# A pre-norm transformer block on eight cores: the engines' calls in another order, weight pieces contiguous in memory, the tail in single chunks

## The diff under test

The lists of calls of TensorE, ScalarE, VectorE and GpSimd are put in another order. The scores of steps 2 and 3 stand ahead of pair 4's projection, pair 3's cast stands ahead of the last weight piece's. The QKV weights are stored piece by piece, so that each piece is one contiguous stretch of memory. Of the idle products two stand between the sums of the first norm and the transposes (four before) and six between the transposes and the first projection (two before; the words of the change speak of two behind pair 1's projection, in the code they stand ahead of the first). In the tail the sums of w2, the Gram products and the down products are called in single chunks or halves, and two down chunks stand behind the second `up`. The Gram product's second extra column is -1, which takes one small VectorE operation out of the third norm. Semaphore waits and three PSUM places follow the new order. Not shown below: the middle of the lists (steps 4 to 14), reordered in the same manner.

```diff
@@ -22,6 +22,7 @@
 P = 128
 CORES = 8
+W_PIECES = ((0, 1), (1, 2), (2, 4), (4, 8))
...
@@ -153,12 +151,13 @@
...
-        ps_up = [[bank[2][:, c * P:(c + 1) * P] for c in range(HC)], [bank[n][:, P:2 * P] for n in (1, 4, 5, 3)]]
+        ps_up = [[bank[2][:, c * P:(c + 1) * P] for c in range(HC)],
+                 [bank[n][:, a * P:(a + 1) * P] for n, a in ((1, 1), (4, 1), (5, 1), (5, 2))]]
...
-        ps_w2 = bank[7][:, 2 * P:]
+        ps_w2 = bank[6][:, 2 * P:]
...
@@ -231,7 +230,7 @@
...
-        WARM = (6, 4, 2)
+        WARM = (6, 2, 4)
...
@@ -243,7 +242,8 @@
...
             for n, (a, z) in enumerate(W_PIECES):
-                sp.dma_start(w_sb[:, a:z], w_qkv[:, a:z]).then_inc(w_loaded[n], 16)
+                piece = w_qkv[a * P * 3 * PD:z * P * 3 * PD].rearrange("(p r) -> p r", p=P)
+                sp.dma_start(w_sb[:, a:z].rearrange("p n c d -> p (n c d)"), piece).then_inc(w_loaded[n], 16)
...
@@ -261,7 +261,8 @@
...
-            nc.gpsimd.memset(gT[:], 1.0).then_inc(zeroed, 1)
+            nc.gpsimd.memset(gT[:, :, :, P:P + 1], 1.0)
+            nc.gpsimd.memset(gT[:, :, :, P + 1:], -1.0).then_inc(zeroed, 1)
...
@@ -325,16 +326,16 @@
             v_low(1)
             join_qk(1)
             join_qk(2)
+            normalise(2)
+            normalise(3)
             join_qk(3)
-            normalise(2)
             join_qk(4)
-            normalise(3)
             join_qk(5)
             join_qk(6)
-            join_qk(7)
             normalise(4)
             normalise(5)
             normalise(6)
+            join_qk(7)
...
@@ -342,8 +343,8 @@
             normalise(11)
             normalise(12)
             normalise(13)
+            normalise(14)
             ln2_power(0)
-            normalise(14)
             w2_gains()
...
@@ -405,54 +406,55 @@
...
-                    act.wait_ge(up_made, HC if f == 0 else HC + c + 1)
+                    act.wait_ge(up_made, HC if f == 0 else HC + (c + 1 if c < 2 else HC))
...
-            for n in range(2):
-                for c in range(2):
-                    w_high(n, c)
+            w_high(0, 0)
+            w_high(0, 1)
+            w_high(1, 0)
+            w_high(1, 1)
             qk_high(0)
             w_high(2, 0)
             w_high(2, 1)
             qk_high(1)
             v_high(0)
             qk_high(2)
+            qk_high(3)
             w_high(3, 0)
             w_high(3, 1)
-            qk_high(3)
             exponential(0, 0)
             exponential(0, 1)
             exponential(1, 0)
             exponential(1, 1)
             v_high(1)
+            qk_high(4)
+            v_copy(0)
+            qk_high(5)
+            probsT_copy(0)
+            probsT_copy(1)
+            exponential(2, 0)
             weight_sum(0)
-            v_copy(0)
-            probsT_copy(0)
-            qk_high(4)
-            probsT_copy(1)
-            qk_high(5)
-            exponential(2, 0)
             exponential(2, 1)
             exponential(3, 0)
             exponential(3, 1)
-            weight_sum(1)
...
@@ -502,15 +504,16 @@
             for j in range(QT):
                 nc.vector.tensor_scalar(xn[:, j], x_sb[:, j], mv[:, j, 0:1], rstd[:, j:j + 1],
                                         ALU.subtract, ALU.mult).then_inc(x_normed, 1)
-            q_low(0)
-            for j in range(QT):
+            def xT_high(j):
+
                 dve.wait_ge(xT_made, j + 1)
                 nc.vector.tensor_copy(xT_hi[:, j * P:(j + 1) * P], ps_xT[j]).then_inc(xT_half, 1)
-            for j in range(QT):
+
+            def xT_low(j):
+
                 dve.wait_ge(xT_half, j + 1)
                 nc.vector.tensor_tensor(xT_lo[:, j * P:(j + 1) * P], ps_xT[j], xT_hi[:, j * P:(j + 1) * P].bitcast(F32),
                                         ALU.subtract).then_inc(xT_ready, 1)
-            q_low(1)
...
@@ -612,7 +617,7 @@
...
-                dve.wait_ge(w2_summed, 1)
+                dve.wait_ge(w2_summed, 4)
...
@@ -646,16 +651,14 @@
             def ln3(f):
                 dve.wait_ge(gram_made, HC * (f + 1))
-                sums = ps_gram[f][:, P:P + 1]
-                nc.vector.tensor_scalar(sum_sq[:, f:f + 1], sums, sums, -LN_EPS * HID * HID, ALU.mult, ALU.add)
-                nc.vector.tensor_tensor_reduce(out=diagonal[:, f], in0=ps_gram[f][:, 0:P], in1=ident[:], scale=1.0,
-                                               scalar=0.0, op0=ALU.mult, op1=ALU.add,
-                                               accum_out=sq_sum[:, f:f + 1]).then_inc(sq_ready, 1)
+                nc.vector.tensor_scalar(sum_sq[:, f:f + 1], ps_gram[f][:, P:P + 1], ps_gram[f][:, P + 1:P + 2],
+                                        LN_EPS * HID * HID, ALU.mult, ALU.add).then_inc(sq_ready, 1)
                 dve.wait_ge(sq_ready, f + 1)
-                nc.vector.scalar_tensor_tensor(out=var3[:, f:f + 1], in0=sq_sum[:, f:f + 1], scalar=float(HID),
-                                               in1=sum_sq[:, f:f + 1], op0=ALU.mult,
-                                               op1=ALU.subtract).then_inc(var3_ready, 1)
-                nc.vector.tensor_scalar(neg_mean[:, f:f + 1], sums, -1.0 / HID, None, ALU.mult).then_inc(mean_ready, 1)
+                nc.vector.tensor_tensor_reduce(out=diagonal[:, f], in0=ps_gram[f][:, 0:P], in1=ident[:], scale=float(HID),
+                                               scalar=sum_sq[:, f:f + 1], op0=ALU.mult, op1=ALU.add,
+                                               accum_out=var3[:, f:f + 1]).then_inc(var3_ready, 1)
+                nc.vector.tensor_scalar(neg_mean[:, f:f + 1], ps_gram[f][:, P + 1:P + 2], 1.0 / HID, None,
+                                        ALU.mult).then_inc(mean_ready, 1)
...
+            xT_high(0)
+            q_low(0)
+            xT_high(1)
+            xT_low(0)
+            xT_low(1)
+            q_low(1)
             qk_low(0)
             q_low(2)
-            dve.wait_ge(consts, 2)
             qk_low(1)
             mask_and_max(0)
             v_low(0)
             qk_low(2)
+            mask_and_max(1)
+            qk_low(3)
             q_low(3)
-            mask_and_max(1)
             invert(0)
-            qk_low(3)
+            v_copy(1)
             invert(1)
-            v_copy(1)
+            qk_low(4)
             mask_and_max(2)
             mask_and_max(3)
-            qk_low(4)
             qk_low(5)
             out_copies(0)
             invert(2)
-            v_copy(2)
             mask_and_max(4)
             invert(3)
+            v_copy(2)
+            qk_low(6)
             mask_and_max(5)
-            qk_low(6)
+            invert(4)
             qk_low(7)
-            invert(4)
...
@@ -743,13 +751,13 @@
             ln2_end(1)
             norm_h(1)
             w2_rows()
-            residual(0)
             affine_h(1)
-            residual(1)
             ln3(0)
             subtract_mean(0)
+            residual(0)
+            residual(1)
+            ln3(1)
             output(0)
-            ln3(1)
             subtract_mean(1)
             output(1)
...
@@ -862,14 +870,13 @@
                 pe.wait_ge(abs_done, 2)
                 nc.tensor.matmul(ps_abs, ones[:], abs_sum[:], start=True, stop=True).then_inc(abs_total, 1)
-            def w2_sums():
+            def w2_sums(n, half):
                 pe.wait_ge(tern_ready[1], 1)
                 pe.wait_ge(gain_ready, 1)
-                pe.wait_ge(h0_ready, 1)
-                for n in range(2):
-                    for c in range(HC):
-                        last = nc.tensor.matmul(ps_w2[:, n * E:(n + 1) * E], gc2[:, n, c:c + 1].to_broadcast([P, P]),
-                                                tern[:, 1, c * P:(c + 1) * P], start=c == 0, stop=c == HC - 1)
+                pe.wait_ge(probsT_ready, key_tiles(STEPS - 1))
+                for c in range(half * HC // 2, (half + 1) * HC // 2):
+                    last = nc.tensor.matmul(ps_w2[:, n * E:(n + 1) * E], gc2[:, n, c:c + 1].to_broadcast([P, P]),
+                                            tern[:, 1, c * P:(c + 1) * P], start=c == 0, stop=c == HC - 1)
                 last.then_inc(w2_summed, 1)
...
@@ -883,8 +890,6 @@
                 pe.wait_ge(h0_ready, f + 1)
                 pe.wait_ge(late_probsT_ready, 1)
                 for c in chunks:
-                    if (f, c) == (1, HC - 1):
-                        pe.wait_ge(x_bias_ready, 2)
                     nc.tensor.matmul(ps_up[f][c], tern[:, 0, c * P:(c + 1) * P], h0T[:, f],
                                      start=True, stop=True).then_inc(up_made, 1)
...
@@ -897,7 +902,9 @@
             def down(f, chunks):
                 pe.wait_ge(w2_gained, 1)
                 pe.wait_ge(gelu_done, HC * (f + 1))
-                if f == 1:
+                if f == 0:
+                    pe.wait_ge(rows_ready, 1)
+                else:
                     pe.wait_ge(x_bias_ready, 1)
...
@@ -916,6 +923,7 @@
                 pe.wait_ge(x_normed, j + 1)
```

(105 more changed lines are left out.)

## What the kernel has to compute

```python
# x: [8, 256, 128] f32; w_qkv [128, 16, 192]; w_out [16, 64, 128]; w1 [512, 128]; w2 [128, 512]
def attn(x, w_qkv, w_out):                    # H = 16 heads, D = 64
    q, k, v = split(einsum('bse,ehd->bshd', x, w_qkv), 3)
    p = softmax(where(tril, q @ k.T / sqrt(64), -0.7 * f32max))
    return einsum('bshd,hde->bse', p @ v, w_out)

def ternary(w):
    scale = 1 / clip(mean(abs(w)), 1e-5)
    return clip(round(w * scale), -1, 1) / scale

def ffn(x):
    h = gelu(layer_norm(x, ln1_g, ln1_b) @ ternary(w1).T + b1)      # exact gelu
    return layer_norm(h, ln2_g, ln2_b) @ ternary(w2).T + b2

x = x + attn(layer_norm(x), w_qkv, w_out)
return x + ffn(layer_norm(x))
```

## Where the time went without the edit

| what | value |
|---|---|
| time, median of 3 | 55.1 us (54.21 to 56.95) |
| time of the profiled execution | 55.13 us |
| its span, slowest core (2) | 53.2 us |
| spans of the other cores | 51.8 to 52.3 us |
| granted TensorE clock on core 2 | 1.0 in every slice |
| busy: PE / DVE / ACT / POOL | 47.3 / 35.7 / 34.9 / 29.4 us |
| last QKV weight piece: issue to landing | 9.8 us, landed at 12.47 us |
| its share of the chain that ended last | 18% |
| TensorE's share of that chain | 66% |

### Profiler output for the unedited kernel

How to read it: one execution, slowest core, us unless ns; L and a number is a source line. 1 busy time by engine, 2 the same in 40 slices (tenths; PEclk the granted TensorE clock), 3 DMA queues, 4 the chain that set the end, 5 groups by cost and what they waited for, 6 DMA issues and landing times.

```text
span 53.2 us, 1267 instructions; the slowest of 8 cores (51.8 to 53.2 us)
## 1 busy us (share of the span) xinstructions
PE 47.3 (89%) x414; PEld 41.1 (77%) x414; DVE 35.7 (67%) x159; ACT 34.9 (66%) x118; POOL 29.4 (55%) x45
## 2 busy tenths in 40 slices
PE   0999996999669999999999999999999999999800
PEld 0999995877358766897988987888778799999600
DVE  0063468793958769959997799984699704885540
ACT  4502329546999999999999989997910964017000
POOL 4925331900679997999994979359540704004210
PEclk9999999999999999999999999999999999999999
DMA  0495799994100000000000000000000000000101
GB/s 0 117 190 121 191 340 324 313 298 158 72 3 0 0 18 0 6 0 0 0 0 0 12 0 0 0 0 0 0 0 0 0 12 0 0 0 0 49 0 49
DMA packets 1573, 3.02 MB, mean 57 GB/s; under 512 B 160, under 2 KB 1056, under 8 KB 1568
## 3 DMA queue, kind: packets, MB, share of 16 engines
q1 hardware_dynamic: 1568, 2.96, 19.3%
HBM read 2.83 MB, written 0.13 MB: 56 GB/s over the span
## 4 chain that ended last, share of the span: by engine, by line
PE 66%; DMA 18%; SPq 3%; POOL 2%; ACT 2%; DVE 1%; issue 1%; DVEq 0%
DMA w_sb<-w_qkv 18%; PE bank L837 13%; PE bank L822 12%; PE bank L806 9%; PE bank L858 8%; PE bank L888 4%; PE bank L894 4%; PE bank L903 3%; PE bank L871 3%; SPq L246 2%; PE bank L776 2%; POOL w_lo L277 2%; ACT w_hi L358 2%; PE bank L778 2%; PE bank L777 2%; PE bank L786 1%
## 5 line engine op out<-in xcount | busy, mean ns | idle before, releaser
L292 POOL TENSOR_TENSOR probs<-probs,inv_total 128x512 f32<-128x512 f32 (+1 forms) x15 | 13.5, 913 | 3.3 <-DVE inv_total L540 3.2
L386 ACT ACTIVATE probs<-probs,neg_max 128x256 f32<-128x256 f32 (+1 forms) x32 | 14.4, 460 | 0.0
L533 DVE CUSTOM_DVE_ANT_0 probs<-bank,mask 128x256 f32<-128x256 f32 (+1 forms) x32 | 9.7, 351 | 0.9 <-PE bank L806 0.8
L822 PE MATMUL bank<-ident,probs 128*128 128x128 f32 x48 | 7.6, 280 | 0.0
L837 PE MATMUL bank<-probsT,v_sb 128*64 128x128 f32 x96 | 7.3, 282 | 0.1
L398 ACT COPY probsT<-bank 128x256 f32<-128x256 f32 x18 | 5.7, 384 | 2.6 <-PE bank L822 2.6
L909 PE MATMUL bank<-ident 128*128 128x128 f32 x24 | 5.3, 406 | 1.4 <-POOL ident L260 1.4
L277 POOL TENSOR_TENSOR w_lo<-w_sb,w_hi 128x128 fp32r<-128x128 f32 (+2 forms) x4 | 2.9, 732 | 6.6 <-ACT w_hi L358 6.6
L386 ACT ACTIVATION_READ_ACCUMULATOR probs<-probs,neg_max 128x1 f32 x32 | 6.5, 202 | 0.0
L837 PEld LDWEIGHTS bank<-probsT,v_sb 128*64 128x64 f32 x96 | 5.2, 136 | 1.5 <-issue 0.9
L358 ACT ACTIVATE w_hi<-w_sb 128x128 fp32r<-128x128 f32 (+2 forms) x8 | 2.9, 412 | 5.1 <-DMA w_sb<-w_qkv 5.1
(11 more groups left out here) (103 smaller groups left out, 100.2 us busy)
## 6 DMA issues: line engine op xcount, KB each, us to landing
w_sb<-w_qkv SPq DMA_DIRECT2D x1, 768.0 KB, 9.8
wo_sb<-w_out SPq DMA_DIRECT2D x1, 512.0 KB, 10.6
wf_sb<-w_ffn SPq DMA_DIRECT2D x1, 512.0 KB, 11.4
w_sb<-w_qkv SPq DMA_DIRECT2D x2, 192.0 KB, 4.1
w_sb<-w_qkv SPq DMA_DIRECT2D x1, 384.0 KB, 5.8
x_sb<-x SPq DMA_DIRECT2D x1, 128.0 KB, 2.2
out<-y SPq DMA_DIRECT2D x2, 64.0 KB, 1.6
col_sb<-columns SPq DMA_DIRECT2D x1, 71.0 KB, 10.9
```

Of the source, the lines that this page charges most:

```text
L292: nc.gpsimd.tensor_tensor(p_, p_, inv_total[:, s].unsqueeze(2).to_broadcast([P, 2, keys(s)]), ALU.mult).then_inc(probs_ready, 1)
L386: nc.scalar.activation(p_, p_, ACT.Exp, bias=neg_max[:, s, h:h + 1], scale=-1.0, accum_out=total[:, s, h:h + 1]).then_inc(exp_done, 1)
L533: nc.vector.tensor_tensor_reduce(out=probs[:, s, h, 0:k], in0=ps_score[s][h], in1=mask[:, 2 * P - k:], scale=1.0, scalar=MASKED, op0=ALU.a ...
L822: last = nc.tensor.transpose(ps_T[s][:, o:o + P], probs[:, s, h, kt * P:(kt + 1) * P], ident[:])
```

## On the chip

Change in run time: +2.0%.

The kernel after takes 55.66 us (median of four, 55.47 to 55.79), against 54.75 us for the kernel before (54.21 to 56.95): a ratio of 1.020, 95% interval 1.015 to 1.025. It is slower by about 1.1 us; the time forecast was 54.2 us. Some executions fall into a slower state, which the ratios leave out and the medians keep: the 56.95 us here is one, and of the four behind a median of 56.58 us further down two are, while the other two took 55.98 us.

The account below looks back on a forecast made before the run. The prediction took TensorE to bound the kernel, with only idle time ahead of 16 us to win. 55.1 - 0.6 (waits) - 0.15 (tail) - 0.2 (contiguous pieces) gave about 54.1 or 54.2; predicted 54.2 us, range 53.1 to 55.2.

Parts of the forecast that it names:

- TensorE sets the end: From 16 us to its last product at 50.3 us TensorE hardly pauses; order can win only idle time ahead of 16 us.
- 0.93 us of TensorE's idle time ahead of pair 4: TensorE's idle time hanging on the last weight piece; 0.6 us expected back, up to 0.9 us on a later landing.
- The sum: The whole kernel's time: 55.1 us less 0.6, 0.15 and 0.2 us, about 54.1 or 54.2 us.
- Pair 3's cast ahead of the last piece's: On ScalarE, casting pair 3 first ends its wait behind the piece's casts until 13.55 us; part of the 0.6 us gain.
- the two waits ahead of pair 4: TensorE idle 0.46 us before pair 4's first product, 0.47 us before its second, both blamed on GpSimd's correction until about 15.0 us.
- The idle products: Around the transposes: two fewer ahead gain some 0.7 us, four more behind at 0.22 us each eat that: about zero.
- the rival that the prediction named, the later start: Six idle products at 0.46 us each: real work 1.4 us later, first projection 0.8 us longer, 56.4 us; over 2% slower: 0.08.
- The scores of steps 2 and 3 ahead of pair 4: Scores of pairs 2 and 3, 0.9 us of ready products, placed ahead of pair 4; part of the 0.6 us gain.
- Tail and memory layout: Single chunks in the tail may give 0.15 us; faster transfer through contiguous weight pieces, priced by no row, counted as 0.2 us.

Follow-up runs that it names:

- a median of 56.58 us further down: The kernel after with the early lists of ScalarE, VectorE and TensorE in the order of before, idle products as after: 56.58 us, ratio 1.026.

## Looking back

### Why the prediction was wrong

**The main cause.** TensorE sets the end, and the new order gives it more time without work: it starts its first projection 0.45 us later (7.35 against 6.90 us, medians of eight cores), is idle for 0.62 us more between 13 and 20 us (0.80 against 0.18), and for 0.30 us more behind 34 us (0.35 against 0.05). Most of this is the new order of the first 20 us. The first half of the new lists, put alone into the kernel before, took 55.38 us against 54.69 us (ratio 1.011, interval 1.000 to 1.022) and ended VectorE's last output 0.81 us later. The second half, put alone into it with the tail and the contiguous weights, took 54.62 us (ratio 0.998, 0.994 to 1.002), though its 0.30 us of new idle time is there as well; in the profiled execution a first projection that started 0.20 us earlier made up for most of it.

**The step that failed first: the idle time was read from the slowest core.** The prediction took 0.93 us of TensorE's idle time ahead of pair 4, and expected 0.6 us of it back. That gap existed on core 2 alone, where the last weight piece landed at 12.47 us. On the other seven cores TensorE lost 0.18 us there; on six of them the piece had landed before ScalarE asked for it, and its casts started at 11.0 to 11.3 us without a wait. So there was next to nothing to win on seven cores of eight, and the change brought the wait ahead of pair 4 to about 0.70 us on all of them. The spans of 51.8 to 52.3 us beside the 53.2 us of core 2 were on the table. The sum also started too high: 55.1 us is the time of the execution with that late core, and with a fourth execution the median is 54.75 us.

**Pair 3's cast ahead of the last piece's: counted as part of the gain, it gained nothing.** With the piece there already, putting another cast ahead delays the piece's casts. They start 1.12 us later in the median core (12.38 against 11.26 us), 0.45 us of it from the later first projection. ScalarE now stands still for some 0.15 us ahead of that cast, as pair 3's products are not ready, and the first exponential, behind the same casts in both orders, loses 0.65 us, that is 0.2 us more than the start. This 0.2 us is ScalarE's and read from the traces; no run put that cast back alone, and that it costs anything at the end is not shown.

**The collision of two engines was not seen.** Of the two waits ahead of pair 4 the prediction blamed GpSimd's rest for both, while the row of the first (0.46 us) names VectorE's. A rest is what rounding a piece of weights leaves over. The change moved the call of that row, VectorE's rest of the last piece's queries, behind the rest of pair 3. It now starts 0.3 us behind GpSimd's rest of the keys and takes 1.53 us instead of 0.68, on all cores: on core 7 it ends 0.54 us behind GpSimd's call (13.86 + 1.30 = 15.16 us, then 15.70 us), as if it had waited for that call. TensorE waits 0.70 us for it ahead of pair 4, and ScalarE 0.58 us for pair 4 behind that. With this one call back ahead of GpSimd's start it took 0.69 us, GpSimd's 1.54 us, and the kernel 55.28 us, ratio 1.013 instead of 1.020: about 0.4 us. The Trainium skill, in "SBUF — State Buffer", section "Who interferes with whom", says that a VectorE instruction with two inputs in SBUF contends with a GpSimd instruction that reads SBUF, and that the order of issue decides which of them blocks. The trace agrees both ways: the later one lost 0.85 us on VectorE after, and 0.4 us on GpSimd before.

**The idle products: forecast at about zero, they cost 0.2 to 0.35 us.** These are products of the identity that only fill TensorE. The sum said that two fewer ahead of the transposes would give 0.7 us and four more behind, at 0.22 us each, would take it; by these terms alone that is a loss of 0.2 us. The transposes start only 0.5 us earlier (5.88 to 5.39 us, medians), since on most cores they now wait for the norm on VectorE, and the six products between them and the first projection hold it up for 1.3 to 1.9 us, by core. The first projection is late by 0.45 us. With the idle products as before the kernel took 55.29 us, ratio 1.014: 0.35 us less, of which the last output's start shows 0.20 us. This was the rival that the prediction named, the later start, at a third of its price of 1.4 us; the first projection itself did not get longer.

**"TensorE sets the end" held.** From the start of its first projection to the end of its last product TensorE works 41.3 to 41.6 us, less its idle time, in the kernels before and after and in all six variants that were run; what differs is when it starts and how long it stands still. So the order could win or lose idle time only, as forecast, but not only ahead of 16 us: the two waits of the new second half between 36 and 40 us (0.15 us for ScalarE's copy of transposed probabilities, 0.17 us for VectorE's, on all eight cores) were put at nothing. The scores of steps 2 and 3 ahead of pair 4 did keep TensorE at work, as forecast, and yet it stood still for 0.70 us behind them. ScalarE is as full as TensorE from 24 to 28 us, but stands still for 1.7 us between 28 and 40 us (1.8 us after).

**Tail and memory layout.** From the last exponential to the last output 12.80 us went by before and 12.77 us after, where 0.15 us was forecast as a gain. The last weight piece took 7.9 to 8.8 us from issue to landing after (8.2 to 9.8 before). But it landed at 10.6 to 11.5 us, and ScalarE came to it at 11.9 to 12.6 us, so the 0.2 us counted for it was worth nothing here. Whether contiguous pieces make a landing as late as core 2's rarer, no run tells.

**What stays open.** Three parts are shown by runs: the idle products (0.35 us), the collision (0.4 us) and, with the tail and the memory layout, the second half (the kernel after without them took 55.38 us, 0.3 us less). Together they make about 1.05 of the 1.1 us, but no run undid all three at once, and the second half's part is taken from one run of four executions. Why the first projection started 0.20 us earlier with the second half alone is open: the same ten idle products ahead of it ended at 5.44 to 6.08 us, by core, instead of 5.85 to 6.09. Two runs that gave the early lists their old order up to the second transposes, and left the rest, came out at ratios of 1.026 and, with the idle products as before too, 1.016. At the seam TensorE waited for 0.86 us ahead of pair 6, so their times say little; but ScalarE's last exponential of step 3, which does not need pair 6, started at 20.01 us in the second of them, as before (20.02), and not at 21.17 as after.

### What to carry to other kernels

Before pricing a wait, see how many cores have it: the profile shows the slowest one, and a change made for its late transfer is paid by all the others. When two engines work on the same tiles at the same time, their order of start is part of the schedule; here a call that started 0.6 us later against its neighbour took twice as long. Add up start, idle time and work of the engine that sets the end: a half of a change that comes out level can still hold idle time. To undo half of a reordering, cut the lists where all engines have done the same calls, or the seam brings waits that neither kernel has.

### What was not expected of the hardware

The same VectorE call on 128x512 elements took 0.68 us when it started 0.16 us ahead of a GpSimd call of the same shape and 1.53 us when it started 0.31 us behind it; GpSimd's took 1.68 and 1.30 us. The loss fell on whichever started second. The idle products of the identity took 0.47 us each at the start of the kernel after (eight in 3.78 us on core 7) and 0.21 to 0.32 us each behind the transposes, by core; the granted clock of core 7 reads 1.00, the upper of its two levels, from 0 to 5 us and from 5 to 8 us alike.
